# A top-512 search by two bits per step instead of one, with the expert weights transposed inside it, and a re-ordered start of the experts

## What was changed

- The search has 15 steps of two bits. VectorE counts against three candidates, one pass each; one matmul adds up the three columns; the three comparisons are folded into the next three candidates by one exclusive-or reduction. The step constants stand in tables written at the start. The loop of six rounds of five is written out.
- TensorE transposes one half of an expert's weights after each count matmul. ScalarE copies them out, with three rows of the gather table between two copies. GpSimd instead of ScalarE scales the residual.
- After the fifth index set TensorE transposes the rows of expert 0 and does its first product; the other three index sets follow.
- GpSimd issues 15 gathers before the first scatter, then three after each expert's scatters (two after expert 5's).
- The second product's output is handed on in two halves, each in its own PSUM bank; the index stage has two banks instead of four.

```diff
-    SCORE_BITS, UNROLL = 30, 5
+    SCORE_BITS = 30
+    DIGITS = SCORE_BITS // 2
...
-        H_B, O_B, RANK_B = (4, 5), (6, 7), (4, 5, 6, 7)
+        H_B, O_B, RANK_B = (4, 5), (6, 7), (6, 7)
+
+        INDEXED = 4
+        GATHERED = (15, 18, 21, 24, 27, 30, 32, 32, 32)
...
-                    sp.dma_start(raw1[:, es], fc1s[es].rearrange("e (c p) d -> p e c d", p=P)).then_inc(s_raw, 16)
-                    sp.dma_start(raw2[:, es], fc2s[es].rearrange("e d f -> d e f")).then_inc(s_raw, 16)
+                    sp.dma_start(raw1[:, es], fc1s[es].rearrange("e (c p) d -> p e c d", p=P)).then_inc(s_raw[h], 16)
+                    sp.dma_start(raw2[:, es], fc2s[es].rearrange("e d f -> d e f")).then_inc(s_raw[h], 16)
...
+                pool.wait_ge(s_res, n + 1)
+                for t in range(NT):
+                    last = pool.tensor_scalar(x_sb[:, t, :], x_sb[:, t, :], res_scale[:, t:t + 1], res_bias[:, t:t + 1],
+                                              ALU.mult, ALU.add)
+                last.then_inc(s_init, 1)
...
-                def gather(e):
-                    pool.wait_ge(s_idxi, n * E + e + 1)
+                def gather(s):
+                    e = s // NJ
+                    if s % NJ == 0:
+                        pool.wait_ge(s_idxi, n * E + e + 1)
+                    pool.indirect_dma_start(
+                        out=rows[:, s, :], out_offset=None, in_=table[n],
+                        in_offset=bass.IndirectOffsetOnAxis(ap=idx[:, s:s + 1], axis=0)).then_inc(s_rows[e], 16)
+
+                def scatter(e):
+
                     for j in range(NJ):
-                        s = e * NJ + j
-                        pool.indirect_dma_start(
-                            out=rows[:, s, :], out_offset=None, in_=table[n],
-                            in_offset=bass.IndirectOffsetOnAxis(ap=idx[:, s:s + 1], axis=0)).then_inc(s_rows[e], 16)
-
-                def scatter(e):
-
-                    pool.wait_ge(s_os, n * E + e + 1)
-                    if e:
-                        pool.wait_ge(s_sc, 64 * (n * E + e))
-                    for j in range(NJ):
+                        if j % 2 == 0:
+                            pool.wait_ge(s_os, 2 * (n * E + e) + j // 2 + 1)
+                        if e and j == 0:
+                            pool.wait_ge(s_sc, 64 * (n * E + e))
                         s = e * NJ + j
                         pool.indirect_dma_start(
                             out=total[n], out_offset=bass.IndirectOffsetOnAxis(ap=idx[:, s:s + 1], axis=0),
                             in_=osb[:, e % 2, j, :], in_offset=None, compute_op=ALU.add).then_inc(s_sc, 16)
 
 
-                AHEAD = 4
-                for e in range(AHEAD):
-                    gather(e)
+                for s in range(GATHERED[0]):
+                    gather(s)
                 pool.wait_ge(s_acc, 16 * (n + 1))
                 for e in range(E):
                     scatter(e)
-                    if e + AHEAD < E:
-                        gather(e + AHEAD)
+                    for s in range(GATHERED[e], GATHERED[e + 1]):
+                        gather(s)
...
-                for t in range(NT):
-                    last = nc.scalar.activation(zt[:, t, 0:D], xn[:, t, :], ACT.Identity, scale=rstd[:, t:t + 1])
-                last.then_inc(s_z, 1)
-                act.wait_ge(s_res, n + 1)
-                for t in range(NT):
-                    last = nc.scalar.activation(x_sb[:, t, :], x_sb[:, t, :], ACT.Identity,
-                                                bias=res_bias[:, t:t + 1], scale=res_scale[:, t:t + 1])
-                last.then_inc(s_init, 1)
-
-                def weights(e):
-                    k = tr + NXB + 3 * e
+                def weights(g):
+                    k = tr + NXB + g
                     act.wait_ge(s_tr, k + 1)
-                    nc.scalar.copy(w1T[:, e, :], tr_bank(k)).then_inc(s_trf, 1)
-                    act.wait_ge(s_tr, k + 2)
-                    nc.scalar.copy(w2T[:, e, :, :],
-                                   tr_bank(k + 1).rearrange("p (c d) -> p c d", c=NC)).then_inc(s_trf, 1)
-
-                weights(0)
+                    if g % 2:
+                        i = nc.scalar.copy(w2T[:, g // 2, :, :], tr_bank(k).rearrange("p (c d) -> p c d", c=NC))
+                    else:
+                        i = nc.scalar.copy(w1T[:, g // 2, :], tr_bank(k))
+                    i.then_inc(s_trf, 1)
+
+                for g in range(NWB):
+                    for t in range(3 * g, min(3 * g + 3, NT)):
+                        last = nc.scalar.activation(zt[:, t, 0:D], xn[:, t, :], ACT.Identity, scale=rstd[:, t:t + 1])
+                        if t == NT - 1:
+                            last.then_inc(s_z, 1)
+                    weights(g)
                 for e in range(E):
                     for c in range(NC):
                         k = (n * E + e) * NC + c
                         act.wait_ge(s_h, k + 1)
                         if e >= 2 or n:
-                            act.wait_ge(s_o, n * E + e - 1)
+                            act.wait_ge(s_o, 2 * (n * E + e - 1))
                         nc.scalar.activation(hT[:, e % 2, c, :], psum[:, H_B[k % 2], :], ACT.Gelu_apprx_tanh,
                                              bias=b1T[:, e * NC + c:e * NC + c + 1]).then_inc(s_g, 1)
-                    if e + 1 < E:
-                        weights(e + 1)
...
-                with pe.Fori(0, SCORE_BITS // UNROLL) as i:
-                    for u in range(UNROLL):
-                        pe.wait_ge(s_mask, i * UNROLL + (n * SCORE_BITS + u + 1))
-                        pe.matmul(psum[:, B_CNT, 0:1], same_bf, lane_cnt[:, 0:1], start=True, stop=True).then_inc(s_cnt, 1)
+                def turn_weights(g):
+                    e, w = g // 2, g % 2
+                    pe.wait_ge(s_raw[e // 4], 32 * (n + 1))
+                    pe.wait_ge(s_trf, weights_read(n, max(g - 1, 0)))
+                    bank = tr_bank(tr + NXB + g)
+                    for c in range(NC):
+                        part = raw2[:, e, P * c:P * c + P] if w else raw1[:, e, c, :]
+                        last = pe.transpose(bank[:, P * c:P * c + P], part, ident)
+                    last.then_inc(s_tr, 1)
+
+                for k in range(DIGITS):
+                    pe.wait_ge(s_mask, n * DIGITS + k + 1)
+                    pe.matmul(psum[:, B_CNT, 0:3], same_bf, lane_cnt[:, 0:3], start=True, stop=True).then_inc(s_cnt, 1)
+                    turn_weights(k)
+                turn_weights(NWB - 1)
...
-                pe.wait_ge(s_hold, n + 1)
-                passed_of(0)
-                for e in range(E):
-                    if e + 1 < E:
-                        passed_of(e + 1)
-                    index_of(e)
-
...
                 def turn_rows(e):
                     pe.wait_ge(s_rows[e], 64 * (n + 1))
-                    pe.wait_ge(s_trf, weights_read(n, 2 * e + 1))
-                    bank = tr_bank(tr + NXB + 3 * e + 2)
+                    if e < 2:
+                        pe.wait_ge(s_trf, weights_read(n, NWB - 1 + e))
+                    else:
+                        pe.wait_ge(s_yT, n * E + e - 1)
+                    bank = tr_bank(tr + NXB + NWB + e)
                     for j in range(NJ):
                         last = pe.transpose(bank[:, P * j:P * j + P], rows[:, e * NJ + j, 0:D], ident)
                     last.then_inc(s_tr, 1)
...
 
                 def second_half(e):
                     pe.wait_ge(s_g, (n * E + e + 1) * NC)
-                    if n * E + e >= 2:
-                        pe.wait_ge(s_os, n * E + e - 1)
                     for j in range(NJ):
-                        o = psum[:, O_B[e % 2], P * j:P * j + P]
+                        if j % 2 == 0 and n * E + e >= 1:
+                            pe.wait_ge(s_os, 2 * (n * E + e - 1) + j // 2 + 1)
+                        o = psum[:, O_B[j // 2], P * (j % 2):P * (j % 2) + P]
                         for c in range(NC):
                             last = pe.matmul(o, hT[:, e % 2, c, P * j:P * j + P], w2T[:, e, c, :],
                                              start=(c == 0), stop=(c == NC - 1))
-                    last.then_inc(s_o, 1)
-
-                turn_weights(0)
-                turn_rows(0)
+                        if j % 2:
+                            last.then_inc(s_o, 1)
+
+                pe.wait_ge(s_hold, n + 1)
+                passed_of(0)
                 for e in range(E):
-                    first_half(e)
                     if e + 1 < E:
-                        turn_weights(e + 1)
+                        passed_of(e + 1)
+                    index_of(e)
+                    if e == INDEXED:
+                        turn_rows(0)
+                        first_half(0)
+                for e in range(E):
+                    if e:
+                        first_half(e)
+                    if e + 1 < E:
                         turn_rows(e + 1)
```

(86 more changed lines are left out.)

## The program it belongs to

```python
x = x + 0.5 * _L0_ffn_ref(_layernorm(x), gate_w, ln_w, ln_b, fc1s, b1s, fc2s, b2s)
x = x + _L0_attn_ref(_layernorm(x), Wq, Wk, Wv, Wo, pek, pev)
x = x + 0.5 * _L0_ffn_ref(_layernorm(x), gate_w, ln_w, ln_b, fc1s, b1s, fc2s, b2s)

def _L0_ffn_ref(x, gate_w, ln_w, ln_b, fc1s, b1s, fc2s, b2s):   # 4096 tokens, n = 8 experts, k = 512
    scores = softmax(xf @ gate_w.T, axis=-1)
    vals, idx = top_k(scores.T, k)                              # each expert takes its best 512 tokens
    y = layernorm(xf[flat_idx]) * ln_w + ln_b                   # gather
    h = gelu(einsum('knd,nfd->knf', y, fc1s) + b1s)
    out = (einsum('knf,ndf->knd', h, fc2s) + b2s) * kept_w[..., None]
    return xf.at[flat_idx].add(out)                             # scatter-add
```

## Where the time went without the edit

| what, in the profiled execution | us |
|---|---|
| span of the profiled execution (runs without the profiler: 868.12 to 871.19) | 873.5 |
| TensorE busy in matmuls | 606.5 (69%) |
| VectorE busy | 485.6 (56%) |
| GpSimd busy | 232.3 (27%) |
| second expert layer: first search step begins | 698.59 |
| second expert layer: first gather is issued | 749.00 |
| second expert layer: first scatter is issued | 777.52 |
| second expert layer: last scatter is issued | 862.92 |
| first expert layer: first scatter is issued | 121.78 |

### Its profile

One profiled execution on the slowest core, in us unless ns is written; L12 is line 12 of the kernel. 1 busy time (PEld: TensorE's weight loads), 2 busy tenths in 40 slices (PEclk: granted clock), 3 DMA queues, 4 the chain that ended last, 5 costly groups with the idle time before them and its releaser, 6 DMA issues.

```text
span 873.5 us, 25189 instructions
## 1 busy us (share of the span) xinstructions
PE 606.5 (69%) x10830; PEld 486.8 (56%) x10830; DVE 485.6 (56%) x1566; ACT 291.3 (33%) x487; POOL 232.3 (27%) x236
## 2 busy tenths in 40 slices
PE   3711899750674689998999889999864711899850
PEld 2700466540332578887888788888753700466540
DVE  7577422223751458586878677768779367422220
ACT  3580144350443133333333333333312580134310
POOL 5000548865344000000000000014220000558764
PEclk9999999985785669899999999999997555599985
DMA  5552123335389745556556445644462442123332
GB/s 134 179 156 60 39 27 43 45 31 109 122 222 232 144 64 99 76 95 82 97 85 101 76 96 80 113 74 103 87 139 68 154 129 70 36 29 45 44 28 21
DMA packets 104604, 79.30 MB, mean 91 GB/s; under 512 B 25753, under 2 KB 97586, under 8 KB 104370
## 3 DMA queue, kind: packets, MB, share of 16 engines
q1 hardware_dynamic: 91058, 62.78, 34.3%
q0 software_dynamic: 13440, 14.95, 11.0%
HBM read 50.64 MB, written 27.01 MB: 89 GB/s over the span
## 4 chain that ended last, share of the span: by engine, by line
PE 38%; DVE 25%; POOL 15%; issue 13%; DMA 6%; ACT 2%; SPq 1%; DVEq 0%; POOLq 0%; ACTq 0%
PE banks L1032 8%; DVE arena L1390 5%; PE banks L1089 5%; POOL out_dram L578 5%; POOL x_mid L578 5%; PE banks L1058 5%; PE banks L1035 4%; POOL arena L567 3%; PE banks L1099 3%; DMA key_parts<-arena 2%; PE banks L873 2%; DVE arena L1150 2%; PE banks L1050 2%; DMA x_mid<-arena 2%; PE banks L896 1%
## 5 line engine op out<-in xcount | busy, mean ns | idle before, releaser
L812 ACT ACTIVATE arena<-banks 128x1024 f32<-128x1024 f32 x96 | 98.3, 1024 | 198.5 <-PE banks L1058 198.5
L1390 DVE TRANSPOSE_TENSOR_REDUCE arena<-banks 128x32 f32<-128x1024 f32 x96 | 120.0, 1250 | 44.9 <-PE banks L1035 37.5
L1032 PE MATMUL banks<-arena 128*128 128x32 bf16 x3072 | 127.8, 194 | 15.3 <-issue 8.0
L1032 PEld LDWEIGHTS banks<-arena 128*128 128x128 bf16 x3072 | 106.9, 101 | 37.7 <-issue 33.8
L567 POOL DMA_INDIRECT arena<-table,arena x64 | 61.7, 964 | 121.2 <-DVE arena L1300 102.7
L1035 PE MATMUL banks<-arena 96*128 96x64 bf16 x1536 | 81.0, 198 | 5.0 <-issue 5.0
L627 POOL COPY arena<-arena 128x576 f32<-128x576 f32 x8 | 5.3, 667 | 290.8 <-PE banks L1089 287.3
L743 ACT ACTIVATE arena<-banks,arena 128x512 f32<-128x512 f32 x64 | 44.0, 687 | 93.4 <-PE banks L961 93.4
L1058 PE MATMUL banks<-arena 128*128 128x64 bf16 x1536 | 64.3, 197 | 3.3 <-issue 3.3
L961 PE MATMUL banks<-arena 128*128 128x512 f32 x128 | 64.2, 637 | 1.8 <-DVE arena L1332 1.8
L1035 PEld LDWEIGHTS banks<-arena 96*128 96x128 bf16 x1536 | 62.0, 101 | 5.8 <-issue 5.8
(11 more groups left out here) (184 smaller groups left out, 1009.1 us busy)
## 6 DMA issues: line engine op xcount, KB each, us to landing
query_parts<-arena SPq DMA_DIRECT2D x8, 768.0 KB, 5.6
arena<-query_parts SPq DMA_DIRECT2D x16, 384.0 KB
table<-arena SPq DMA_DIRECT2D x2, 2176.0 KB, 9.4
arena<-in_L_ffn_fc2s_dram SPq DMA_DIRECT2D x4, 1024.0 KB, 10.7
arena<-query_parts SPq DMA_DIRECT2D x16, 256.0 KB
arena<-query_parts SPq DMA_DIRECT2D x32, 128.0 KB
key_parts<-arena SPq DMA_DIRECT2D x8, 384.0 KB, 6.0
arena<-query_parts SPq DMA_DIRECT2D x16, 192.0 KB
```

The source lines that it names most:

```text
L812: nc.scalar.activation(dst, psum[:, 2 * r:2 * r + 2, :].rearrange("p u (h n) -> p u h n", h=H), ACT.Exp, scale=HD ** -0.5).then_inc(s_prob, 1)
L1032: pe.matmul(sc[:, :, 2 * a:2 * a + 2], rel_k[:, y:y + P], q_st[:, r, :, q0 + 2 * a:q0 + 2 * a + 2], start=(a == 0), stop=False, skip_group ...
L1390: step(v.tensor_reduce(mp, psum[:, 2 * (s % 3):2 * (s % 3) + 2, :].rearrange("p u (h n) -> p (u h) n", n=32), AX.X, ALU.max, apply_transpo ...
```

## Measured

Run time went up by 0.57%.

The kernel after takes 875.21 us (median of 20 runs, 870.18 to 882.93) against 870.65 us before (median of 20 runs, 863.47 to 875.38). The ratio is 1.0057, 95% interval 1.0034 to 1.0079: the change makes the kernel slower by about 5 us. The profiled execution of before (span 873.5 us) was one of its longer ones, so the two traces show only 1.3 us of the difference (span after: 874.8 us).

What follows compares the result with a forecast made beforehand. Search, index stage and GpSimd's chain of gathers and scatters were taken to bound both expert layers. The search saves about 6.2 us per layer, the experts nothing; summed as two times about 5.5 us, this gives 858 us, range 850 to 867.

Steps and rivals of the forecast that it cites:

- this part brings nothing: Experts' stage of each layer: GpSimd's waits come to about 16.5 us together, as before, so no gain.
- all three pieces lie on the path, twice: Both expert layers: serial search, index stage and the chain set by GpSimd's instruction order all bound the time.
- two times 5.5 us: Total gain over the two expert layers, about 5.5 us each, giving 858 us.
- The search: VectorE and TensorE search: 15 steps of 2.18 us replace 30 steps taking 38.94 us; about 6.2 us less per layer.
- the forecast 32.7: Search in one expert layer: 15 steps of 2.18 us, 32.7 us in all.
- The experts: GpSimd's gathers and scatters: 99 us of issues unchanged; waits of about 4.5, 3.4, 6 and 2.7 us.
- The forecast's other way out: Strongest contrary case, both layers: search gains nothing, late rows cost more, 874 us; slower was given 0.09.
- late rows: In the contrary case, rows of experts 6 and 7 complete late and cost 2 to 3 us more per layer.
- steps of 2.7 us: In the contrary case, GpSimd's residual work or TensorE's transposes stretch search steps to 2.7 us, so the search gains nothing.

## Afterwards

### Why the prediction was wrong

**Main cause.** The change came out 0.6% slower because its gain in the two layers was given back twice. Its order of gathers, 15 ahead and three per expert, makes the rows of experts 6 and 7 land late: with the old order of 16 and four put back alone, everything else as changed, the kernel took 854.76 us instead of 875.21, 1.6% below the kernel before. The rows of experts 6 and 7 then hold up GpSimd's scatters by 4.4 to 4.7 and 7.1 to 7.3 us. And its new tables move the attention's buffers by 360 bytes: with 24 bytes of padding, which put them on a multiple of 64 bytes again, the change was level with the kernel before (ratio 0.9999, 0.9968 to 1.0029), and the move alone, in the kernel before, cost 0.49%. The first leaves less than half of the 10.1 us that the search and what lies around it gained, the second tips the balance.

**The step that failed.** Two terms of the sum were put at nothing and were not nothing. One is the experts' stage ("this part brings nothing"), which got 5.7 us longer in the two layers together; it is taken up below. The other is the attention: the sum held the two expert layers only ("all three pieces lie on the path, twice", two times 5.5 us) and so took the attention between them as unchanged, without a word on it. It was not: with the place of the buffers put right, and nothing else, the ratio to the kernel before fell from 1.0057 to 0.9999, some 5 us. (The two traces show 496.73 us for the attention instead of 490.56, but such single lengths scatter as much: the kernel with the old order of gathers, at the same place, had 490.90.) The part of the buffers' place that counts, by the medians, is where the attention's loads write. Moving those three buffers alone to the changed place cost 0.39% (0.10 to 0.69%); moving them alone to a multiple of 128 bytes gained 1.6%, 13 us. My own first explanation was another one: TensorE reads the probabilities in pieces of 16 bytes, and at the changed place such a matmul takes 280 ns instead of 273. That is true, but the time did not follow it: with only this buffer at the bad place modulo 64, and those behind it 64 bytes further, the kernel was 2% faster, and with all others moved and this one kept it was 0.42% slower. The Trainium skill, page SBUF — State Buffer, section Door 1: The DMA port swizzle, in its note on cachelines, states lines of 16 bytes and a penalty for each access that crosses to a new one; the medians agree (280 to 282 ns at 8 modulo 16, 273 ns at 0 modulo 16, at 48 modulo 64 too), but they are not what set the time.

**The search: right mechanism, its gain a fifth too large.** The forecast took 2.18 us a step and 6.2 us off each layer. Measured were 2.22 to 2.24 us for most steps and 2.31 to 2.59 for four of the first layer's and two of the second's. In the second layer the search took 33.80 us in all. From scores to first gather 4.8 us went in the first layer and 5.3 in the second. The weight transposes did fit between the steps. The table from which the rows are gathered, finished later than before, did land in time: its store was issued at 727.12 us instead of 705.35 (rows before and after), and the first gather, at 748.23, was released by VectorE's index and not by the table.

```profile
705.35 0.38 SPq L410 DMA_DIRECT2D table<-arena  x1
```

```profile
727.12 0.38 SPq L418 DMA_DIRECT2D table<-arena  x1
```

Of the 1.1 us by which the second layer's search was longer than the forecast 32.7, some 0.4 us are GpSimd's residual work: an operation of VectorE with two inputs took 0.43 instead of 0.17 us beside it. The Trainium skill, page SBUF — State Buffer, section Who interferes with whom, says that a VectorE instruction with two SBUF inputs contends with a GpSimd one that reads SBUF; the trace agrees, with 0.43 us for an operation with two such inputs, and no lengthening of the operation beside it that reads one input from PSUM (0.16 us).

**The experts: right mechanism, waits sized too small.** The forecast saw that the rows of experts 6 and 7 come late and that TensorE takes them ahead of the product the next scatter needs. It put GpSimd's waits at 4.5, 3.4, 6 and 2.7 us, about 16.5 in all, "as before: this part brings nothing". They were 3.98, 4.43, 7.13 and 2.46 (18.0 us) in the second layer and 4.86, 4.69, 7.27 and 2.40 (19.2 us) in the first. The wait for the last rows was sized at 6 us and measured 7.1 to 7.3: after 7.49 us of idleness the four transposes took 1.12 us and the product 4.95, where in the busy stages of the kernel before they took 0.63 and 3.74.

```profile
780.00 0.63 PE L952 MATMUL banks<-arena 128*128 128x128 f32 x4 [0.47 <-ACT arena L731]
780.47 3.74 PE L971 MATMUL banks<-arena 128*128 128x128 f32 x32
```

The granted clock from 843 to 849 us was 0.68 of full speed in the mean: behind the idleness it was 0.50 (1.2 GHz) until 846 us, and from 847 us 1.00 (2.4 GHz). By these rows the low level cost 0.5 us in the transposes and some 0.6 in the first half of the product, an estimate, which is the size of what the 6 us lacked. From first gather to last scatter the stage grew by 3.8 us in the first layer and 1.9 in the second, 5.7 together; 3.3 and 1.5 of that are the waits, the rest lies in the issues.

**The account.** The forecast was 11.0 us below its baseline, the measurement 4.6 above: 15.6 us apart. The place is 5.0 of that (1.0057 to 0.9999; 1.7 to 8.3 by the two intervals, an estimate), the experts' stage 5.7, the two searches 2.3 (2 x 6.2 - 10.1). Against that stands 1.4 us which the forecast's sum had dropped without saying why: it counted 5.5 us a layer, where its terms, 6.2 us for the search and nothing for the experts, make 6.2. That leaves 4.0 us, which no run assigns: by the stages the change should gain 4.4 us with the place put right, and it came out level. The forecast's other way out, 874 us, came within 1.2 us of the measurement, and partly by luck: its late rows did cost about as much as it said, but its steps of 2.7 us did not come, and what stood in their place, the moved buffers, was not in it.

**What stays open.** That the place of the loads' destinations changes the attention's time is shown by the two kernels that move these alone, and that their packets get shorter or longer with it by the traces. That the packets' length is what shortens the attention, and how, is argued only. TensorE's matmuls that read these buffers kept their 194 and 196 to 197 ns, so its reading of them is not the way. But TensorE's stalls without a recorded releaser fell from 22.3 to 11.7 us where the packets got shorter, and in the same stretch the queue that brings instructions moves packets of 16,384 bytes, 70 of them at 1.3 us each in the mean before. Whether the stalls wait for instructions delayed by the loads was not tested. Nor do the stalls explain the slower kernels: with everything moved they were 21.8 us, with the three buffers alone moved to the changed place 18.7.

### What to carry to other kernels

A few words of new constants placed ahead of other buffers are part of a change: compare the traces stage by stage, look first at the stage that nobody touched, and test the place alone by padding. Where an engine with a fixed order (here GpSimd) issues inputs and outputs by turns, follow the last inputs to the output that waits for them: one gather fewer per round looked like one wait fewer and cost two larger ones. A forecast that finds a stage "as before" has not asked what the stage would be without the one harmful part; here that was 9.5 and 8.0 us in the two layers.

### What was not expected of the hardware

The place of a load's destination within a partition set how long its packets took: 82 to 83 ns in the mean for 1,024 bytes where the buffers start at a multiple of 128 bytes, 94 to 95 at 64 modulo 128, and 96 to 102 at 40 or 48 modulo 64, all counted from the start of the SBUF tensor that holds them. Sixty-four bytes of padding, in the one case, were worth 13 us of 871. The Trainium skill, page DMA: Bandwidth & Descriptors, section How a descriptor splits into AXI transactions, says that a descriptor which does not start at a multiple of 256 bytes fetches the bytes below it too. It says this of what is fetched, not of the place that is written. Were it to hold there too, then in its beats of 32 bytes the fast place here (128 modulo 256) would be 36 beats and the slower one (64 modulo 256) 34, an estimate by that page; the runs show the opposite order. That is no test of the page: its rule was not made for destinations, and where the tensor itself starts in the partition is not on record.
